# Gathers paced by their own landing: GpSimd waits for seven of a block's eight gathers before it issues the next block's

## Chip, cores and metric

The kernel runs on one core of one Trainium2 chip. The metric is the device time of that core in microseconds; the time before is 4222.16 us, the median of 3 runs (4221.87 to 4223.82).

## The reference

A graph layer over 12,500 nodes of 64 features and 412,500 edges, sorted by destination, all in float32:

```
h     = relu(layernorm(x))                              # 12500 x 64
h0    = pe @ W0 + b0                                    # 412500 x 64, from 32 edge attributes
t     = gelu(gelu(h0) @ W1 + b1) @ W2 + b2
score = (h0 + t) @ W3 + b3                              # 412500 x 64
msg   = h[src] * score                                  # a row of h gathered for each edge
out   = x + (segment_sum(msg, dst) / max(count(dst), 1)) @ Wo + bo
```

## The kernel before

**Blocks.** The edges are cut into `NB` = 403 blocks of 1024 edges, each of 8 tiles of 128 edges (the last block has 7). Five engines each run a stream over all blocks and meet at semaphores.

**TensorE** computes, for block b, the first two layers with the edges along the columns (`first`, line 415, and `second`, line 421), and the folded last layers in eight small matmuls (`last`, line 430), which leave the score of the block in PSUM and raise `score_done`. Between the two, `sums` (line 439) multiplies the messages of block b - 1 by a one-hot matrix of their destinations. In its stream the order is second(b), first(b + 1), sums(b - 1), last(b).

**ScalarE** applies the two GELUs (lines 370 and 375).

**GpSimd** fetches the rows `h[src]` of each edge: `gather` issues one indirect DMA for each tile (line 323), of 128 rows of 256 bytes, into one of `G_RING` = 16 slots of `rows`. Each raises `gathered[slot]` by 16 when it has landed. Blocks 0 to 5 (`RAW`) read `x` itself, since h isn't ready; from block 6 on they read h from a table in DRAM, and GpSimd waits for that table once (line 331). From block 16 on `gather_ahead` waits, before the gathers of block b + 16, for the message of block b (`msg_done`, line 337: the slot is free) and, in every second block, for a score 12 blocks behind the one to be gathered (`score_done`, line 340). A semaphore is raised at line 321 ahead of each block's gathers.

**VectorE** multiplies score by gathered rows (`message`, line 599), after waiting for `score_done` and for all eight gathers of the block; then it adds the window of sums of the block before to `acc` (line 701), and makes the one-hot matrix of the next block (line 591), a tensor_tensor with both inputs in SBUF.

**SyncE** loads each block's edges twice: `pair` (line 230), issued when the slot's first layer is done, and `act_in` (line 235), issued when the slot's score is done. Every eighth block it also loads indices.

**Ends.** Until about 150 us the layer norm of x is computed and h stored, the destinations' bounds are reduced and the first messages made. After block 391 the messages pause while `project_early` (line 468) multiplies the finished sums by Wo; eleven more blocks follow, and a last projection.

The wait of the messages on the gathers is

```
dve.wait_ge(score_done, b + 1)
dve.wait_ge(gathered[s % G_RING], (uses(b, G_RING) - 1) * 16 * TILES + 16 * n)
```

where `uses(b, 16)` is b // 16 + 1, and n the tiles of the block.

Of the kernel before, what the change touches and what calls it, by code (L numbers as in the profile page):

```python
# [32 lines left out]
TILES = 8  # L33
# [15 lines left out]
G_RING = 16  # L49
IDX_GROUP = 8  # L50
IDX_GROUPS = 4
LAG = 12
IN_RING = 4
RAW = 6
LN_ROWS = 25
CHUNKS = -(-NB // P)


# [13 lines left out]
def edge_gated_layer(nc, x, edges, src, dst, dst_rows, weights, out):  # L72

    with ExitStack() as ctx:
        def sb(name, shape, dt=F32):
            return ctx.enter_context(nc.sbuf_tensor(name, shape, dt))
# [4 lines left out]
        def sem(name):  # L81
            return ctx.enter_context(nc.semaphore(name))

        h_dram = nc.dram_tensor("h_rows", [N, D], F32, kind="Internal").ap()
        bounds_dram = nc.dram_tensor("block_bounds", [2, CHUNKS * P], I32, kind="Internal").ap()

# [12 lines left out]
        acc = sb("acc", [DC, N + WIN])  # L99
        ln_d = sb("ln_d", [P, 4, LN_ROWS, D])  # L100
        ln_sq = sb("ln_sq", [P, 2, LN_ROWS, D])
        ln_sum = sb("ln_sum", [P, 4, LN_ROWS])
        ln_var = sb("ln_var", [P, 4, LN_ROWS])
        ln_std = sb("ln_std", [P, 4, LN_ROWS])

        dst_i = sb("dst_i", [P, NB, TILES], I32)
        dst_rel = dst_i[:, :, :].bitcast(F32)
        rows_i = sb("rows_i", [P, 2, BLOCK], I32)
        bounds = sb("bounds", [P, 2, CHUNKS], I32)
        base_b = sb("base_b", [P, NB], I32)  # L110
# [51 lines left out]
        attr_in = [sem(f"attr_in{s}") for s in range(IN_RING)]  # L162
        idx_in = [sem(f"idx_in{q}") for q in range(IDX_GROUPS)]
        gathered = [sem(f"gathered{s}") for s in range(G_RING)]
        h0_done = sem("h0_done")
        g1_done = sem("g1_done")
        h1_done = sem("h1_done")
        g2_done = sem("g2_done")
        score_done = sem("score_done")
# [20 lines left out]
        y_nodes = out[0:N_EARLY, :].rearrange("(p c) d -> p c d", p=EP)  # L190
        LN_STEPS = NC // LN_ROWS

# [6 lines left out]
        def blocks_loop(eng, first, end, unroll, step):  # L199

            turns = (end - first) // unroll
            if turns < 2:
                turns = 0
            else:
                with eng.Fori(0, turns) as i:
                    for u in range(unroll):
                        step(i * unroll + (first + u), first + u)
            for b in range(first + turns * unroll, end):
                step(b, b)

        def uses(b, ring):

            return (b >> ring.bit_length() - 1) + 1

        def tiles_of(b):
            return LAST_TILES if isinstance(b, int) and b == NB - 1 else TILES
# [5 lines left out]
        def _(sp):  # L222
# [26 lines left out]
            sp.dma_start(dst_i[:, :, :], dst).then_inc(dst_in, 16)  # L249
            for c in range(CHUNKS):  # L250
                n = len(range(c, NB, CHUNKS))
                if c >= 2:

                    sp.wait_ge(bounds_step, 1 + 2 * (c - 1))
                sp.dma_start(rows_i[0:n, c % 2, :], dst_rows[c:NB:CHUNKS, :]
                             ).then_inc(rows_in[c % 2], 16)
# [5 lines left out]

            sp.wait_ge(bounds_step, 1 + 2 * CHUNKS)
            sp.dma_start(bounds_dram.rearrange("m (p c) -> p m c", p=P), bounds[:, :, :]
# [46 lines left out]
        @block.gpsimd  # L311
        def _(pool):
            pool.iota(iota_i[:, :], pattern=[[1, WIN]], base=0, channel_multiplier=0
                      ).then_inc(set_up, 1)

            def gather(b, s, table):
                slot, part, at = s % G_RING, s // IDX_GROUP % IDX_GROUPS, s % IDX_GROUP
                if at == 0:
                    pool.wait_ge(idx_in[part], uses(b, IDX_GROUP * IDX_GROUPS) * 16)

                pool.sem_inc(gathers_begun, 1)  # L321
                for t in range(tiles_of(b)):
                    pool.indirect_dma_start(  # L323
                        rows[:, slot, t, :], None, table,
                        bass.IndirectOffsetOnAxis(ap=idx[:, part, at, t:t + 1], axis=0),
                    ).then_inc(gathered[slot], 16)

            for b in range(RAW):
                gather(b, b, x)

            pool.wait_ge(h_out, 16 * LN_STEPS)
            for b in range(RAW, G_RING):
                gather(b, b, h_dram)

            def gather_ahead(b, s):

                pool.wait_ge(msg_done, b + 1)
                if s % 2 == 0:

                    pool.wait_ge(score_done, b + (G_RING - LAG + 1))  # L340
                gather(b + G_RING, s + G_RING, h_dram)

            blocks_loop(pool, 0, NB - G_RING, IDX_GROUP * IDX_GROUPS, gather_ahead)


# [182 lines left out]
        def _(dve):  # L528
            own = [0]

            def chained(ins):

                own[0] += 1
                ins.then_inc(ln_step, 1)
                dve.wait_ge(ln_step, own[0])
# [9 lines left out]
            def source(k):  # L545
                if k < LN_STEPS:
                    return xs[:, k * LN_ROWS:(k + 1) * LN_ROWS, :]
                n = jobs[k][0]
                flat = rows[:, 0:RAW, :, :].rearrange("p b t d -> p (b t) d")
                return flat[:, (k - LN_STEPS) * n:(k - LN_STEPS + 1) * n, :]  # L550

            def centre(k):
                n, parts = jobs[k]
                d, s = ln_d[0:parts, k % 4, 0:n, :], ln_sum[0:parts, k % 4, 0:n]
                if k < LN_STEPS:
                    dve.wait_ge(x_in[k], 16)
                else:

                    per = RAW // (len(jobs) - LN_STEPS)
                    for b in range((k - LN_STEPS) * per, (k - LN_STEPS + 1) * per):  # L560
                        dve.wait_ge(gathered[b], 16 * TILES)

                    dve.wait_ge(h_out, 16 * LN_STEPS)
                chained(dve.tensor_reduce(s, source(k), AX_X, ALU.add))
                chained(dve.tensor_scalar(s, s, 1.0 / D, None, ALU.mult))
                dve.tensor_tensor(d, source(k), s.unsqueeze(2).to_broadcast([parts, n, D]),
                                  ALU.subtract).then_inc(ln_centred, 1)
# [26 lines left out]
            def message(b, s):  # L594

                dve.wait_ge(score_done, b + 1)
                n = tiles_of(b)
                dve.wait_ge(gathered[s % G_RING], (uses(b, G_RING) - 1) * 16 * TILES + 16 * n)
                dve.tensor_tensor(msg[:, s % 2, 0:n, 0:D],  # L599
                                  ps_s[s % 2][:, 0:n * D].rearrange("p (t d) -> p t d", d=D),  # L600
                                  rows[:, s % G_RING, 0:n, :], ALU.mult).then_inc(msg_done, 1)

            def rel_of(b):
                return dst_rel[:, one(b), :].rearrange("p o t -> p (o t)")

            centre(0)
            for k in range(LN_STEPS):
                if k + 1 < LN_STEPS:
                    centre(k + 1)
                variance(k)  # L610
                finish(k)


            for c in range(CHUNKS):
                n = len(range(c, NB, CHUNKS))
# [9 lines left out]
            dve.tensor_copy(w_last[:, :], ps_s[0][0:D + DE + 1, 0:D]).then_inc(w_last_ready, 1)  # L625

            centre(LN_STEPS)
            for k in range(LN_STEPS, len(jobs)):
                if k + 1 < len(jobs):
                    centre(k + 1)  # L630
                variance(k)
                finish(k)
                if k == LN_STEPS:

                    dve.wait_ge(raw_ready, 1)
                    message(0, 0)
# [67 lines left out]
            def narrow(b, s):  # L704

                one_hot(hot[:, s % 2, :, :], rel_of(b))
                message(b, s)
# [113 lines left out]
```

## Time and profile before

| What | Value |
|---|---|
| Median of 3 runs | 4222.16 us |
| The profiled execution, its own time | 4220.49 us |
| Its span, first to last instruction | 4218.6 us |
| TensorE busy (matmul) | 3684.7 us, 87% |
| GpSimd busy | 3177.7 us, 75% |
| ScalarE busy | 986.9 us, 23% |
| VectorE busy | 708.5 us, 17% |
| Mean granted TensorE clock | 0.531 of full speed |

The profile is of one execution; its own time lies 1.89 us above its span. Busy time of an engine leaves out what its sequencer does alone (waits, register operations, the time between one instruction and the next). "Idle before" is the time in which an engine stood still ahead of an instruction, and behind the arrow stands what ended it; "issue" means that the profile shows nothing that it waited for. A q behind an engine's name (POOLq) means its sequencer. A line such as L323 is line 323 of the kernel.

### The profile page before, as it was taken

Reading aid. Unit: us, or ns where it says so; the run is one execution under the profiler, and the core shown is the slowest. Engines: PE = TensorE matmul, PEld = TensorE weight load, DVE = VectorE, ACT = ScalarE, POOL = GpSimd, SP = SyncE. Lnnn points to the kernel's source line nnn. Section 1 sums busy time; section 2 is a strip of 40 time slices with the busy share of each in tenths; the row PEclk is TensorE's granted clock in tenths of the full one; section 3 lists DMA queues with packets and bytes.
Section 4 is the critical chain, followed back from the end, with each engine's and each line's share of the span. In section 5 each row is a group of like instructions: output and inputs, shape, how many; then the busy total and the mean of one; then the engine's idle time right before and its main releaser. Section 6 shows DMA issues by size and latency. Waiting matters only on the chain.

```text
span 4218.6 us, 44240 instructions
## 1 busy us (share of the span) xinstructions
PE 3684.7 (87%) x14718; PEld 2476.2 (59%) x14719; DVE 708.5 (17%) x1345; ACT 986.9 (23%) x1329; POOL 3177.7 (75%) x3228
## 2 busy tenths in 40 slices
PE   0699899889898998899899989988999889989989
PEld 0465566566556655665566556655655666556576
DVE  3421111111111111111111111111111111111131
ACT  2332222222222222222222222222222222222212
POOL 6777777777777777777777777777777777777774
PEclk9975555555555555555555555555555555555555
DMA  3222222222222222222222222222222222222212
GB/s 117 69 63 53 50 52 51 53 51 51 51 52 52 51 52 52 51 51 52 52 51 51 54 51 51 51 53 51 51 52 53 51 51 52 53 51 51 50 41 62
DMA packets 223534, 227.46 MB, mean 54 GB/s; under 512 B 118278, under 2 KB 118407, under 8 KB 223090
## 3 DMA queue, kind: packets, MB, share of 16 engines
q0 software_dynamic: 103136, 105.82, 13.4%
q1 hardware_dynamic: 119802, 117.75, 9.6%
q10 hardware_dynamic: 520, 3.20, 0.2%
q14 instruction: 68, 0.56, 0.0%
q8 instruction: 8, 0.13, 0.0%
HBM read 220.11 MB, written 6.40 MB: 54 GB/s over the span
## 4 chain that ended last, share of the span: by engine, by line
POOL 70%; issue 22%; PE 5%; DMA 2%; SPq 1%; DVE 1%; POOLq 1%; ACT 0%; DVEq 0%; ACTq 0%
POOL rows L323 70%; DMA rows_i<-in_dst_rows 2%; SPq L225 1%; PE ps_sa L430 1%; PE ps_sb L430 1%; PE ps_h1a L468 1%; PE ps_h1b L468 1%; PE ps_wa L439 0%; PE ps_h1a L421 0%; PE ps_h0b L415 0%; PE ps_wb L439 0%; PE ps_h0a L415 0%; PE ps_h1b L421 0%; POOLq L321 0%; POOLq L340 0%
## 5 line engine op out<-in xcount | busy, mean ns | idle before, releaser
L323 POOL DMA_INDIRECT rows<-h_rows,idx x3175 | 3123.2, 984 | 976.2 <-issue 966.9
L430 PE MATMUL ps_sa<-w_last,act_in 97*128 97x64 f32 x3232 | 713.4, 413 | 69.7 <-DVE w_last L625 69.4
L430 PEld LDWEIGHTS ps_sa<-w_last,act_in 97*128 97x128 f32 x3232 | 696.0, 326 | 71.3 <-DVE w_last L625 71.0
L430 PE MATMUL ps_sb<-w_last,act_in 97*128 97x64 f32 x3216 | 711.4, 414 | 0.0
L430 PEld LDWEIGHTS ps_sb<-w_last,act_in 97*128 97x128 f32 x3216 | 694.1, 326 | 1.5 <-issue 1.5
L439 PEld LDWEIGHTS ps_wb<-ln_sq,msg 128*65 128x65 f32 x3216 | 360.5, 224 | 502.9 <-DVE msg L599 487.9
L439 PEld LDWEIGHTS ps_wa<-ln_sq,msg 128*65 128x65 f32 x3230 | 362.3, 224 | 495.3 <-DVE msg L599 480.9
L375 ACT ACTIVATE act_in<-ps_h1a,wp 64x512 f32<-64x512 f32 x404 | 276.1, 684 | 1527.0 <-PE ps_h1a L421 1521.9
L375 ACT ACTIVATE act_in<-ps_h1b,wp 64x512 f32<-64x512 f32 x402 | 274.8, 684 | 1404.5 <-PE ps_h1b L421 1399.4
L439 PE MATMUL ps_wb<-ln_sq,msg 128*65 128x64 f32 x3216 | 397.0, 315 | 196.3 <-DVE msg L599 196.3
L439 PE MATMUL ps_wa<-ln_sq,msg 128*65 128x64 f32 x3230 | 399.2, 315 | 188.9 <-DVE msg L599 188.9
L599 DVE TENSOR_TENSOR msg<-ps_sb,rows 128x512 f32<-128x512 f32 x201 | 139.0, 692 | 1655.9 <-DMA rows<-h_rows,idx 1589.8
L599 DVE TENSOR_TENSOR msg<-ps_sa,rows 128x512 f32<-128x512 f32 x202 | 139.6, 691 | 1634.5 <-DMA rows<-h_rows,idx 1566.4
L421 PE MATMUL ps_h1a<-g,wp 128*128 128x512 f32 x404 | 398.8, 1090 | 15.2 <-ACT g L370 13.5
L421 PE MATMUL ps_h1b<-g,wp 128*128 128x512 f32 x402 | 396.8, 1090 | 15.8 <-ACT g L370 15.8
L415 PE MATMUL ps_h0a<-pair,wp 64*128 64x512 f32 x404 | 409.0, 1113 | 0.0
L415 PE MATMUL ps_h0b<-pair,wp 64*128 64x512 f32 x402 | 406.0, 1111 | 0.0
L591 DVE TENSOR_TENSOR ln_sq<-dst_i,iota 128x512 f32<-128x512 f32 x403 | 277.8, 689 | 8.4 <-issue 8.4
L415 PEld LDWEIGHTS ps_h0a<-pair,wp 64*128 64x128 f32 x404 | 98.7, 303 | 295.0 <-issue 294.9
L415 PEld LDWEIGHTS ps_h0b<-pair,wp 64*128 64x128 f32 x402 | 98.0, 303 | 294.8 <-issue 294.8
L370 ACT ACTIVATE g<-ps_h0a,wp 128x512 f32<-128x512 f32 x202 | 139.2, 689 | 116.7 <-PE ps_h0a L415 116.5
L370 ACT ACTIVATE g<-ps_h0b,wp 128x512 f32<-128x512 f32 x201 | 138.3, 688 | 59.4 <-PE ps_h0b L415 58.0
(63 smaller groups left out, 711.0 us busy)
## 6 DMA issues: line engine op xcount, KB each, us to landing
pair<-in_edges SPq DMA_DIRECT2D x403, 128.0 KB
act_in<-in_edges SPq DMA_DIRECT2D x403, 128.0 KB, 2.4
rows<-h_rows,idx POOLq DMA_INDIRECT x3175, 2.5
xs<-in_x SPq DMA_DIRECT2D x4, 781.2 KB
h_rows<-ln_d ACTq DMA_DIRECT2D x4, 781.2 KB
dst_i<-in_dst SPq DMA_DIRECT2D x1, 1612.0 KB, 13.0
idx<-in_src SPq DMA_DIRECT2D x50, 32.0 KB, 2.2
out<-ln_d SPq DMA_DIRECT2D x1, 1530.0 KB
```

The source lines that it names most:

```text
L225: sp.dma_start(idx[:, part, 0:n, :], src[bass.ds(group * IDX_GROUP, n), :, :].rearrange("b p t -> p b t")).then_inc(idx_in[part], 16)
L323: pool.indirect_dma_start(rows[:, slot, t, :], None, table, bass.IndirectOffsetOnAxis(ap=idx[:, part, at, t:t + 1], axis=0),).then_inc(gat ...
L370: act.activation(g1[:, s % 2, :], ps_h0[s % 2][:, :], ACT.Gelu, bias=b0).then_inc(g1_done, 1)
L375: act.activation(act_in[0:D, s % IN_RING, g, :], ps_h1[s % 2][g * D:(g + 1) * D, :], ACT.Gelu, bias=wp[g * D:(g + 1) * D, C_B1:C_B1 + 1]). ...
L415: pe.matmul(ps_h0[s % 2][:, :], w0, pair[:, s % IN_RING, :], start=True, stop=True).then_inc(h0_done, 1)
L421: pe.matmul(ps_h1[s % 2][:, :], w1, g1[:, s % 2, :], start=True, stop=True).then_inc(h1_done, 1)
L430: mm = pe.matmul(ps_s[s % 2][:, t * D:(t + 1) * D], act_in[:, s % IN_RING, g, j * P:(j + 1) * P], w_last[:, :], start=(t == 0), stop=(t == ...
L439: last = pe.matmul(window, msg[:, s % 2, t, :], onehot[:, t, :], start=(t == 0), stop=(t == n - 1))
L468: mm = pe.matmul(ps_h1[k % 2][0:EP, j * DC:(j + 1) * DC], acc[:, c + j:c + j + (EP - 1) * NC + 1:NC], wo, start=(j == 0), stop=(j == n - 1 ...
L591: return dve.tensor_tensor(to, rel.unsqueeze(2).to_broadcast([P, TILES, WIN]), iota_tiles, ALU.is_equal)
L599: dve.tensor_tensor(msg[:, s % 2, 0:n, 0:D], ps_s[s % 2][:, 0:n * D].rearrange("p (t d) -> p t d", d=D), rows[:, s % G_RING, 0:n, :], ALU. ...
```

## The change

The wait on the score 12 blocks back is dropped. In its place GpSimd, ahead of the gathers of every block but the first, waits until the first seven gathers of the block before have landed. For that the count of landings is split: the gathers of tiles 0 to 6 raise `gathered[slot]`, that of tile 7 raises a new semaphore `gathered_end[slot]`, and VectorE waits for both. The ring keeps its 16 slots, and the wait for the free slot stays.

```
-LAG = 12
+PACED = 7
...
+        gathered_end = [sem(f"gathered_end{s}") for s in range(G_RING)]
...
+                if s > 0:
+
+                    pool.wait_ge(gathered[(s - 1) % G_RING],
+                                 uses(b - 1, G_RING) * 16 * PACED)
+
                 pool.sem_inc(gathers_begun, 1)
                 for t in range(tiles_of(b)):
                     pool.indirect_dma_start(
                         rows[:, slot, t, :], None, table,
                         bass.IndirectOffsetOnAxis(ap=idx[:, part, at, t:t + 1], axis=0),
-                    ).then_inc(gathered[slot], 16)
+                    ).then_inc(gathered[slot] if t < PACED else gathered_end[slot], 16)
...
                 pool.wait_ge(msg_done, b + 1)
-                if s % 2 == 0:
-
-                    pool.wait_ge(score_done, b + (G_RING - LAG + 1))
                 gather(b + G_RING, s + G_RING, h_dram)
...
-                        dve.wait_ge(gathered[b], 16 * TILES)
+                        dve.wait_ge(gathered[b], 16 * PACED)
+                        dve.wait_ge(gathered_end[b], 16 * (TILES - PACED))
...
-                dve.wait_ge(gathered[s % G_RING], (uses(b, G_RING) - 1) * 16 * TILES + 16 * n)
+                dve.wait_ge(gathered[s % G_RING], uses(b, G_RING) * 16 * PACED)
+                if n > PACED:
+                    dve.wait_ge(gathered_end[s % G_RING],
+                                (uses(b, G_RING) - 1) * 16 * (TILES - PACED) + 16 * (n - PACED))
```

## Rows read from the trace of the kernel before

**Rows 1.** The page: span, busy time by engine, granted clock in 40 slices.

```profile
span 4218.6 us, 44240 instructions
...
PE 3684.7 (87%) x14718; PEld 2476.2 (59%) x14719; DVE 708.5 (17%) x1345; ACT 986.9 (23%) x1329; POOL 3177.7 (75%) x3228
...
PEclk9975555555555555555555555555555555555555
```

**Rows 2.** The page: the chain that ended last, shares by engine.

```profile
POOL 70%; issue 22%; PE 5%; DMA 2%; SPq 1%; DVE 1%; POOLq 1%; ACT 0%; DVEq 0%; ACTq 0%
```

**Rows 3.** Waits, whole span: us in total, times, longest us.

```profile
DVE msg L599 <- DMA rows<-h_rows,idx: 3156.2, 371, 8.9
POOL rows L323 <- issue: 981.3, 3220, 0.3
```

**Rows 4.** Timeline 2000 to 2031 us: start, us, engine, line, [idle before].

```profile
2002.16 0.95 POOL L323 DMA_INDIRECT rows<-h_rows,idx  x1 [0.30 <-issue]
2003.41 0.94 POOL L323 DMA_INDIRECT rows<-h_rows,idx  x1 [0.30 <-issue]
...
2005.82 0.69 DVE L599 TENSOR_TENSOR msg<-ps_sb,rows 128x512 f32<-128x512 f32 x1 [8.52 <-DMA rows<-h_rows,idx]
...
2006.87 0.69 DVE L591 TENSOR_TENSOR ln_sq<-dst_i,iota 128x512 f32<-128x512 f32 x1
2007.16 1.22 POOL L323 DMA_INDIRECT rows<-h_rows,idx  x1 [0.30 <-issue]
...
2009.93 0.95 POOL L323 DMA_INDIRECT rows<-h_rows,idx  x1 [0.30 <-issue]
...
2012.03 0.32 SPq L235 DMA_DIRECT2D act_in<-in_edges  x1
2012.43 0.94 POOL L323 DMA_INDIRECT rows<-h_rows,idx  x1 [0.30 <-issue]
2012.61 0.47 SPq L230 DMA_DIRECT2D pair<-in_edges  x1
...
2027.67 0.94 POOL L323 DMA_INDIRECT rows<-h_rows,idx  x1 [0.30 <-issue]
2027.91 0.69 DVE L591 TENSOR_TENSOR ln_sq<-dst_i,iota 128x512 f32<-128x512 f32 x1 [0.32 <-issue]
```

**Rows 5.** Tile rows, 245 to 4060 us: its gathers and their time to landing.

```profile
L323 POOL DMA_INDIRECT rows<-h_rows,idx x2969: 940/944/1440, 245.0 to 4059.3; - x198
...
DMA to landing us min/median/max: 2.3/2.4/3.2
```

**Rows 6.** DMA issues, 2073.9 to 2074.5 and 2084.2 to 2085 us: last number is landing.

```profile
rows<-h_rows,idx POOLq DMA_INDIRECT x1, 2.9
...
rows<-h_rows,idx POOLq DMA_INDIRECT x1, 2.3
```

**Rows 7.** Line 321, 80 to 85 us, and the timeline of GpSimd there.

```profile
L321 POOLq EVENT_SEMAPHORE  x2: 17/17/17, 80.6 to 84.7; - x2
...
81.34 0.94 POOL L323 DMA_INDIRECT rows<-h_rows,idx  x1 [8.96 <-DMA h_rows<-ln_d]
```

**Rows 8.** Line 321, 2.9 to 3.1 us, and the first gather in the timeline.

```profile
L321 POOLq EVENT_SEMAPHORE  x1: 17/17/17, 3.0 to 3.0; - x1
...
3.96 1.09 POOL L323 DMA_INDIRECT rows<-in_x,idx  x1 [2.93 <-DMA idx<-in_src]
```

**Rows 9.** Tile rows, 88 to 100 us: time to landing of ten gathers.

```profile
DMA to landing us min/median/max: 3.3/3.4/5.0
```

**Rows 10.** Timeline, VectorE, 4000 to 4219 us: messages of blocks 392, 401 and 402.

```profile
4118.48 0.69 DVE L599 TENSOR_TENSOR msg<-ps_sa,rows 128x512 f32<-128x512 f32 x1 [8.79 <-PE ps_sa L430]
...
4201.10 0.69 DVE L599 TENSOR_TENSOR msg<-ps_sb,rows 128x512 f32<-128x512 f32 x1 [7.55 <-PE ps_sb L430]
...
4206.46 0.63 DVE L599 TENSOR_TENSOR msg<-ps_sa,rows 128x448 f32<-128x448 f32 x1 [3.72 <-PE ps_sa L430]
```

**Rows 11.** Timeline, GpSimd, 4000 to 4219 us: the last gather.

```profile
4170.89 0.94 POOL L323 DMA_INDIRECT rows<-h_rows,idx  x1 [0.30 <-issue]
```

## The prediction

> **What bounds the kernel now.** I read the page first. TensorE has the largest busy share, 87% against GpSimd's 75% [rows 1], but the chain that ended last runs over GpSimd for 70% and over "issue" for 22% [rows 2]: the issue of gathers, one behind the other, sets the end, and TensorE is busy only because its granted clock is 0.5 of full speed, which is 1.2 GHz, from the fourth of 40 slices on [rows 1]. The waits say the same: VectorE waits 3156 us in 371 messages for gathered rows to land, while GpSimd waits for nothing but the 0.30 us between one gather and the next [rows 3]. So neither of the waits at lines 337 and 340 ever holds it.
>
> The timeline gives the cycle. A gather takes 0.94 us and the next starts 0.30 us later: the starts at 2009.93 and 2012.43 are two steps of 1.25 us apart [rows 4]. The gathers that start at 2002.16 and 2003.41 are the seventh and eighth of one block, and the message of that block starts at 2005.82, 2.41 us after the eighth: that is its landing. There is thus no stock of gathered blocks at all, though the ring has 16 slots. One gather in a block takes 1.22 us, the third: it starts at 2007.16, while the one-hot of line 591 runs from 2006.87 to 2007.56, and loses 0.28 us. From 245.0 to 4059.3 us there are 2969 gathers, so the period of a block is 8 x (4059.3 - 245.0) / 2968 = 10.28 us [rows 5], which is 8 x 1.25 + 0.28. TensorE, where it is the bound, needs (4201.10 - 4118.48) / 9 = 9.18 us for one [rows 10].
>
> After block 391 the messages pause for the projection (that of 391 can start at 4059.3 + 2.4, the next is at 4118.48, 57 us later), and the gathers run on: the last starts at 4170.89 [rows 11], its message follows at 4206.46 [rows 10]. The last eleven blocks are TensorE's and have 33 us to spare. What counts is 371 periods of 10.28 us, and the stretch before 245 us.
>
> **What the change removes.** The wait at line 340 never held anything [rows 3]; its register operation lies inside the 0.30 us in which the engine pauses anyway, and pauses of 0.30 us are all alike with and without it. I take 0; the bound is a tenth of a microsecond off the pause in every second block, 0.05 x 371 = 19 us gained. VectorE gets one more wait for a message, on a count that has been reached by then: a few hundredths, off the chain, since GpSimd never waits for the message 16 blocks back.
>
> **What it adds.** Call T the start of a block's seventh gather. The eighth starts at T + 1.25 and ends at T + 2.19; the next block's first started at T + 2.50. Now three things come in line.
>
> First the landing of the seventh. The median of all gathers is 2.4 us, between 2.3 and 3.2 [rows 5]. The seventh is a special one: the loads of act_in and pair are issued at 2012.03 and 2012.61, beside a seventh gather at 2012.43 [rows 4], and such a one (2073.84) landed after 2.9 us, while another (2084.17) took 2.3 [rows 6]. So the bounds are 2.3 and 2.9. The loads follow the message: they are issued 6.21 and 6.79 us after it, and the message starts at T + 3.66. That puts the second at T + 10.45. In a period near 10.9 it falls 0.45 us ahead of the next seventh gather and not 0.18 behind, so that most of its packets are through when those of the gather come. I take 2.5.
>
> Then the way from the landing to the next gather. Today GpSimd's sequencer runs far ahead of the engine: in the stretch after the h table is stored it passes line 321 for one block at 80.6 and for the next at 84.7, eight gathers handed over in 4.1 us, 0.51 us each, when the engine has started three [rows 7]. A wait between blocks is therefore met long before the engine gets there, and costs nothing. A wait for the block's own seventh gather can't be met ahead: the queue runs dry. What a dry queue costs can be seen once: line 321 at 80.6, the first gather behind it at 81.34, so 0.75 us. The lower bound is the ordinary pause, 0.30 [rows 3], if the handing over could overlap; the upper 0.96, from line 321 at 3.0 to the very first gather at 3.96 [rows 8]. I take 0.75, since it is the same code after the same kind of wait, on an engine that has run before.
>
> Last the one-hot. It starts 1.05 us after the message, at T + 4.71, and ends at T + 5.40. The first gather of the next block now starts at T + 2.5 + 0.75 = T + 3.25, the second at T + 4.50, the third at T + 5.75. The third is past it, so the 0.28 us are given back. The second starts 0.21 us before the one-hot; the gather of 2027.67 with a one-hot 0.24 us behind lost nothing [rows 4]. But the margin is thin: where the landing takes 0.2 us more, the second is caught and waits about 0.5 us. I take 0.15 us in the mean; the bounds are 0 and 0.5.
>
> The Trainium skill, page SBUF — State Buffer, section Who interferes with whom, says that a VectorE instruction with two SBUF inputs contends with a GpSimd instruction that reads SBUF, and infers that descriptor generation is not held by a tensor_tensor. The trace shows that it is held here, by 0.28 us. By that inference there would be neither the 0.28 us nor the 0.15, and the new period would be 10.75 us.
>
> The new period: six steps 7.50 + landing 2.50 + restart 0.75 + one-hot 0.15 = 10.90 us, against 10.28: 0.62 us more. Times 371: 230 us.
>
> The Trainium skill, page DMA: Bandwidth & Descriptors, section Anatomy of one DMA, puts a GpSimd DMA at about 2.0 us fixed plus bytes over 436 GB/s, an estimate of 2.08 us for 32 KB, most of it the wait for the write's receipt, and says that semaphore waits happen on the issuing sequencer before dispatch. That speaks against a change that puts this receipt into the issue chain. The trace has 2.4 us from the gather's start; by 2.08 the period would be 10.48.
>
> **The start.** Blocks 0 to 19 are gathered before 245 us. Landings take longer there, 3.3 to 5.0 us in ten gathers from 88 us [rows 9]. By 5 us a block costs 7.50 + 5.0 + 0.75 = 13.25, 3.3 more than 10. Blocks 0 to 5 have about 9 us to spare (GpSimd waits 8.96 us for h [rows 7]), so five of these steps leave some 8 us; two or three more steps before about 120 us add 8, and eleven of the common kind 7. I take 25 us, between 5 and 45. The tail keeps its cover: eleven periods 0.62 longer take 7 of its 33 us.
>
> Sum, against the profiled execution's own time, 4220.5 us: 4220.5 + 230 + 25 = 4475.5. The median of the runs is 1.7 us higher, which changes nothing; I say 4476 us, 6% slower.
>
> **Rivals.** *Hidden behind the eighth gather (faster or no change).* If the hand-over after the wait costs only the ordinary pause, the next gather starts at T + 2.3 + 0.3 = T + 2.6, nearly when it does now, and the one-hot's stall mostly ends before the third gather: 7.5 + 2.3 + 0.3 = 10.10, so 4220.5 - 0.18 x 371 + 10 = 4164. It decides from where landing and restart together are under 2.72 us. For it: the wait is met 0.1 to 0.7 us after the eighth gather's end, a short gap. Against it: the hand-over alone is 0.51 us [rows 7]. With 2.4 + 0.3 and 0.1 of stall it gives 10.3 and 4240, near no change.
>
> *Partly hidden.* Landing 2.35, restart 0.51 (the hand-over alone), no stall: 10.36; 4220.5 + 30 + 20 = 4270.
>
> *Caught both times.* The loads still meet the seventh gather (2.9) and the one-hot the second (0.4): 7.5 + 2.9 + 0.75 + 0.4 = 11.55, 4220.5 + 471 + 35 = 4727. Against it: a period that long moves the loads 1.1 us ahead of the seventh gather, out of its way, so it undoes its own cause.
>
> *The clock.* TensorE is busy 90% of a period at 1.2 GHz (9.18 of 10.28), afterwards 84%. The granted clock fell early and never rose again [rows 1]. If it did rise to 2.4 GHz, score and loads would come earlier, the seventh gather land in 2.4: 7.5 + 2.4 + 0.75 = 10.65, 4245.5 + 0.37 x 371 = 4383. This I count with the forecast.
>
> **Chances.** What the measurement can tell from no change is about 0.2%, 8 us. The forecast (exposed restart, period 10.5 to 11.3, 4245.5 + 82 to 4245.5 + 379, or 4320 to 4640): 0.78. Caught both times, above 4640: 0.10. Partly hidden, 4231 to 4320: 0.06. Hidden: 0.06, of which 0.03 within 0.2% and 0.03 faster. So slower 0.94, same 0.03, faster 0.03. The range leaves out both hidden cases and most of the caught one, and reaches from 4340 (period 10.54) to 4660 (11.40).
>
> **What the profile would show.** Idle of GpSimd ahead of the first gather of each block, 0.9 to 1.2 us, ended by the landing of rows and not by "issue"; 0.30 us elsewhere. Line 321 no more than 0.8 us before a block's first gather. Third gathers back at 0.94 us. Act_in and pair loads 0.4 to 1.1 us before the seventh gather. First gather of block 6 near 90 us instead of 81.34. TensorE at about 84% of a period, VectorE still waiting for gathered rows. I am wrong if the pause ahead of first gathers stays near 0.5 us (restart overlaps), or if many second gathers take over 1.3 us (one-hot).

## Result

The changed kernel takes 4494.99 us (median of 8 runs, 4492.63 to 4500.63) against 4222.2 us before (8 runs, 4221.45 to 4223.82): a ratio of 1.0647, with a 95% interval of 1.0636 to 1.0659. It is 6.5% slower. The forecast was 4476 us, range 4340 to 4660.

The page of the profile after has these lines (the third is the chain that ended last, with the share of each engine; the profiled execution took 4489.71 us itself):

```profile
span 4487.7 us, 44808 instructions
...
PE 3706.7 (83%) x14718; PEld 2490.4 (55%) x14719; DVE 710.2 (16%) x1345; ACT 986.4 (22%) x1329; POOL 3079.2 (69%) x3228
...
POOL 47%; issue 25%; DMA 21%; PE 3%; POOLq 1%; DVE 0%; DVEq 0%
```

Against [rows 1, 2] GpSimd is less busy and not more (69% for 75%), and a new member has come into the chain: the landing of DMAs, 21%. The waits of the changed kernel, for GpSimd alone (us in total, times, longest us):

```profile
POOL rows L329 <- issue: 888.0, 2835, 3.5
...
POOL rows L329 <- DMA rows<-h_rows,idx: 457.7, 382, 5.0
...
POOL rows L329 <- DMA rows<-in_x,idx: 20.9, 5, 7.6
```

In [rows 3] it waited for nothing but issue. Now 387 of its gathers are released by the landing of rows. A stretch of the timeline (start, us, engine, line; the gather is line 329, the message 606, the one-hot 595, the window's addition 708):

```profile
2000.52 0.94 POOL L329 DMA_INDIRECT rows<-h_rows,idx  x1 [0.30 <-issue]
...
2001.77 0.94 POOL L329 DMA_INDIRECT rows<-h_rows,idx  x1 [0.31 <-issue]
...
2003.86 0.94 POOL L329 DMA_INDIRECT rows<-h_rows,idx  x1 [1.15 <-DMA rows<-h_rows,idx]
2004.16 0.69 DVE L606 TENSOR_TENSOR msg<-ps_sa,rows 128x512 f32<-128x512 f32 x1 [8.76 <-DMA rows<-h_rows,idx]
...
2005.11 0.94 POOL L329 DMA_INDIRECT rows<-h_rows,idx  x1 [0.31 <-issue]
2005.23 0.69 DVE L595 TENSOR_TENSOR ln_sq<-dst_i,iota 128x512 f32<-128x512 f32 x1
2006.36 0.94 POOL L329 DMA_INDIRECT rows<-h_rows,idx  x1 [0.30 <-issue]
...
2010.38 0.32 SPq L236 DMA_DIRECT2D act_in<-in_edges  x1
2010.90 0.47 SPq L231 DMA_DIRECT2D pair<-in_edges  x1
2011.34 0.94 POOL L329 DMA_INDIRECT rows<-h_rows,idx  x1 [0.30 <-issue]
```

and the chain over the same block (start, us, what; line 327 is the raise of the counter, which carries the wait):

```profile
2000.52 2.45 DMA rows<-h_rows,idx
2002.97 0.02 issue
2002.99 0.02 POOLq L327
2003.01 0.86 issue
2003.86 0.94 POOL rows L329
```

This is the whole change in five lines. The seventh gather starts at 2000.52 and lands 2.45 us later. The eighth, from 2001.77, is over at 2002.71, and the engine stands still. At 2002.99 the sequencer goes on (called the release from here on), and 0.87 us pass before the first gather of the next block starts. Before the change that gather started 2.50 us after the seventh, now 3.34. The third gather (2006.36) is back at 0.94 us: the one-hot that held it in [rows 4] now starts 0.12 us behind the second one and holds none here.

The gathers of the tile rows between 245 and 4328 us, with their landings, answer to [rows 5]:

```profile
L329 POOL DMA_INDIRECT rows<-h_rows,idx x2989: 938/944/1464, 245.3 to 4327.7; - x200
...
DMA to landing us min/median/max: 2.3/2.4/3.2
```

From the eighth gather of block 20 to that of block 391, 273.3 to 4328.95 us, a period, the time from one block to the next, is 10.93 us (10.28 before). So 371 x 0.651 = 241 us come from the periods, and 273.3 - 245.0 = 28 us from the start: 269.6, of the 269.1 by which the spans differ.

### The profile page after: what moved, and what is told of

The parts are those of the page before. It is cut to its first block, busy times and chain, and to the rows that moved or that the text cites. A ratio compares the mean times of both kernels' runs of the same rounds, so it can differ in the third digit from the quotient of the medians.

```text
span 4487.7 us, 44808 instructions
## 1 busy us (share of the span) xinstructions
PE 3706.7 (83%) x14718; PEld 2490.4 (55%) x14719; DVE 710.2 (16%) x1345; ACT 986.4 (22%) x1329; POOL 3079.2 (69%) x3228
## 4 chain that ended last, share of the span: by engine, by line
POOL 47%; issue 25%; DMA 21%; PE 3%; POOLq 1%; DVE 0%; DVEq 0%
POOL rows L329 47%; DMA rows<-h_rows,idx 21%; PE ps_h1a L471 0%; PE ps_h1b L471 0%; PE ps_sa L433 0%; PE ps_sb L433 0%; POOLq L324 0%; PE ps_wb L442 0%; PE ps_h1a L424 0%; PE ps_wa L442 0%; PE ps_h0a L418 0%; PE ps_h0b L418 0%; PE ps_h1b L424 0%; POOLq L327 0%; PE ps_h1a L482 0%
## 5 line engine op out<-in xcount | busy, mean ns | idle before, releaser
L329 POOL DMA_INDIRECT rows<-h_rows,idx x3175 | 3026.7, 953 | 1332.7 <-issue 875.0
```

The source lines that it names most:

```text
L329: pool.indirect_dma_start(rows[:, slot, t, :], None, table, bass.IndirectOffsetOnAxis(ap=idx[:, part, at, t:t + 1], axis=0),).then_inc(gat ...
```

## Experiments

The experiments ran on three chips; each ratio is to the kernel before on the same chip (its medians there: 4223.6 us for the first four experiments, 4229.3 for the next four, 4231.4 for the last two). The expectations start from 4222, so 7 us of a difference to them belong to the chip in the second four. "Block 20's eighth gather" is compared with 245.0 us in the kernel before. Means and medians over blocks are over blocks 30 to 379.

**The wait one block further back.** Does the loss come from having a wait and a split count at all, or from how near the wait lies?

```
-                if s > 0:
-                    pool.wait_ge(gathered[(s - 1) % G_RING],
-                                 uses(b - 1, G_RING) * 16 * PACED)
+                if s > 1:
+                    pool.wait_ge(gathered[(s - 2) % G_RING],
+                                 uses(b - 2, G_RING) * 16 * PACED)
```

> The wait is for the first seven gathers of block b - 2 in place of b - 1; the split of the count and the second semaphore stay. Theory (the landing of the seventh gather plus the restart of a queue that ran dry, 2.5 + 0.9 us in place of a start 2.5 us after the seventh): these gathers have landed some 10 us before, so the queue never runs dry: 10.28 us a block, 4222 us, third gathers stalled again. Rival (the split count, the extra waits or the pacing as such cost time): well above, 4300 or more.

Measured: 4221.41 us, ratio 0.9994 (0.9984 to 1.0004), a period of 10.29 us. The wait, the second semaphore and the count in two parts cost nothing. All of the loss is in how late the awaited landing comes.

**Six gathers awaited in place of seven**

```
-PACED = 7
+PACED = 6
```

> As the changed kernel, but the wait is for the first six gathers of block b - 1. Theory: the sixth lands 2.4 to 2.8 us after its start, which is 1.2 to 1.5 us after the start T of the seventh, and with the restart of 0.9 the next block's first gather could start at T + 2.1 to T + 2.45, ahead of the T + 2.50 of before: period 10.28, and only the start of the kernel, where landings take 5 us, costs some 10 us: 4225 to 4245. Rival (each block that the sequencer may not run ahead of costs the same, whichever gather it waits for): near 4490.

Measured: 4237.8 us, ratio 1.0034 (1.0023 to 1.0046). The period is 10.29 us again, and the eighth gather of block 20 starts 12 us later than before. One gather more of cover, 1.25 us, removes the whole loss of the steady part, though the sequencer is held within one block just the same. The rival that the holding itself costs is out. GpSimd's waits in this kernel:

```profile
POOL rows L329 <- issue: 962.7, 3133, 4.5
...
POOL rows L329 <- DMA rows<-h_rows,idx: 28.8, 81, 2.4
```

Next to the 457.7 us above nothing is left; 79 of the 81 are the ordinary pause of 0.30 us.

**All eight awaited**

```
-PACED = 7
+PACED = 8
...
-                        dve.wait_ge(gathered_end[b], 16 * (TILES - PACED))
...
-                dve.wait_ge(gathered[s % G_RING], uses(b, G_RING) * 16 * PACED)
+                dve.wait_ge(gathered[s % G_RING], (uses(b, G_RING) - 1) * 16 * PACED + 16 * n)
```

> As the changed kernel, but the wait is for all eight gathers of block b - 1. Theory: no gather covers the wait: the next block starts at T + 1.25 + 2.45 + 0.88 = T + 4.57, the period is 7.49 + 4.57 = 12.06 us, 1.78 over before; with the start 4220 + 371 x 1.78 + 50 = 4930. Rival (the cost of 270 us is one for a drained queue, whatever the landing): near 4500. Rival (loads that meet the last awaited gather make the landing long): the loads fall 2 us ahead of it here, so the landing would be 2.4 and no more.

Measured: 4889.26 us, ratio 1.1572 (1.1553 to 1.1592), period 11.94 us. Its chain:

```profile
2003.51 2.42 DMA rows<-h_rows,idx
2005.93 0.02 issue
2005.96 0.02 POOLq L327
2005.97 0.73 issue
2006.70 0.94 POOL rows L329
```

The eighth gather starts at 2003.51; the landing takes 2.42 us, as expected with the loads well ahead (the load of pair is issued 2.75 us before the awaited gather, in the median), and the next block starts 3.19 us after it. The expectation was 41 us too high mostly because it took 0.88 us for the restart, the time from release to the next gather; here it is 0.75, the figure of [rows 7].

**The score's wait alone taken away**

```
-                if s % 2 == 0:
-
-                    pool.wait_ge(score_done, b + (G_RING - LAG + 1))
```

> The kernel before without the wait on the score 12 blocks back, nothing in its place. All theories: 4222 us, since GpSimd never waited there. If that wait had kept the gathers in a good phase to the loads or the one-hot, it would be slower by 0.1 to 0.4 us a block, 4260 to 4370.

Measured: 4223.35 us, ratio 0.9999 (0.9989 to 1.0009). The removed part of the change is worth nothing, in either direction.

**Small loads beside the gathers**

```
-                load_pair(b + IN_RING, s + IN_RING)
+                load_pair(b + IN_RING, s + IN_RING, 16)
...
-                load_attr(b + IN_RING, s + IN_RING)
+                load_attr(b + IN_RING, s + IN_RING, 16)
```

(the third argument is the number of edges fetched of each half).

> The changed kernel, but from block 4 on the loads of pair and act_in fetch 16 of the 512 edges of a half block each, so that later blocks compute on old edge attributes; all issues and waits stay. Theory: of the 2.5 us that the awaited seventh gather takes to land, 0.1 is the loads' doing, and so are the few stalls of second gathers: landing 2.41, period 7.49 + 2.41 + 0.03 + 0.87 = 10.80, 4495 - 0.13 x 371 = 4445. Rival (the loads are what makes the wait expensive): back near 4222.

Measured: 4458.64 us, ratio 1.0544 (1.0529 to 1.0559): 36 us under the changed kernel in medians, by the ratios 43 us, where 50 were expected. The period is 10.85 us; the sequencer is released 2.46 us after the seventh gather's start in the mean, for 2.52. So the loads are at most a sixth of the loss, not its main cause.

**The wait behind the first gather**

```
                 for t in range(tiles_of(b)):
+                    if t == 1 and s > 0:
+                        pool.wait_ge(gathered[(s - 1) % G_RING],
+                                     uses(b - 1, G_RING) * 16 * PACED)
+                        pool.sem_inc(gathers_begun, 1)
```

> The changed kernel with the same wait moved behind the first gather of the block: gather 1 is handed over at once, gathers 2 to 8 wait for the seven of block b - 1 (one more raise of the counter of line 327 carries the wait). Theory: release at T + 2.5, restart 0.87, so the second gather could start at T + 3.4, ahead of its old T + 3.75: nothing is exposed; period 10.28, with some 12 us more at the start: 4237. Rival (the wait for one's own landing costs in itself): near 4490.

Measured: 4261.59 us, ratio 1.0074 (1.0059 to 1.0088), 25 us over the expectation, 7 of them the chip's. Most of the loss is gone, so the same wait with one more gather of cover is nearly free. Not wholly, and the timeline and the chain say why:

```profile
2007.23 0.32 SPq L236 DMA_DIRECT2D act_in<-in_edges  x1
2007.78 0.94 POOL L328 DMA_INDIRECT rows<-h_rows,idx  x1 [0.30 <-issue]
2007.78 0.47 SPq L231 DMA_DIRECT2D pair<-in_edges  x1
...
2010.28 0.94 POOL L328 DMA_INDIRECT rows<-h_rows,idx  x1 [0.30 <-issue]
...
2011.80 0.94 POOL L328 DMA_INDIRECT rows<-h_rows,idx  x1 [0.57 <-issue]
```

```profile
2010.28 0.51 POOL rows L328
2010.79 1.00 issue
2011.80 0.94 POOL rows L328
```

With the old period the loads are beside the seventh gather again (2007.23 and 2007.78, beside 2007.78), and it lands late: the sequencer goes on at 2010.79, 3.0 us after the gather's start (median over the blocks 3.00), and the second gather starts 1.02 us later. That is T + 4.0 where T + 3.75 would be free. The pause of 0.57 us in place of 0.30 is put down to issue, but it is this wait. Part of it comes back, since the third gather is then held less by the one-hot (its mean is 1.07 us for 1.24); the period is 10.36 us.

**The one-hot earlier, in the kernel before and in the changed one.** This tests the reading of the 0.28 us in the third gather, which decides how much the added wait gives back.

```
                 def step(b, s):
-                    narrow(b, s)
+                    message(b, s)
+                    one_hot(hot[:, (s + 1) % 2, :, :], rel_of(b + 1))
                     add_window(b - 1, s - 1)
```

(with the one-hot of block 2 made ahead of the loop, and the last block without one).

> The kernel before; VectorE makes the one-hot of block b + 1 right behind the message of b, ahead of the window's addition and not behind it, so it starts 0.3 us earlier. Theory (a gather is held when it starts while the one-hot runs, until 0.12 us before its end): the one-hot ends 3.82 us after the start of the eighth gather, the third gather of the next block starts at 3.74, so the stall of 0.28 us a block goes: period 10.00, 4222 - 0.28 x 371 = 4118. Rival (the 0.28 us belongs to the third gather for another reason, or moves to another one): 4222.

Measured: 4112.8 us, ratio 0.9751 (0.9724 to 0.9779), period 9.99 us: 2.5% faster than the kernel before. Four of the six runs took 4111 to 4113 us, two 4142 and 4145; those two have no trace, so why stays open. Even they are 2% faster. Its timeline:

```profile
2004.77 0.69 DVE L599 TENSOR_TENSOR msg<-ps_sa,rows 128x512 f32<-128x512 f32 x1 [8.55 <-DMA rows<-h_rows,idx]
...
2005.38 0.68 DVE L591 TENSOR_TENSOR ln_sq<-dst_i,iota 128x512 f32<-128x512 f32 x1
...
2005.98 0.21 DVE L701 TENSOR_TENSOR acc<-acc,ps_wb 65x64 f32 x1
2006.02 0.94 POOL L323 DMA_INDIRECT rows<-h_rows,idx  x1 [0.30 <-issue]
```

The one-hot ends at 2006.06, 0.04 us after the third gather has started, and that gather takes 0.94 us.

> The same exchange in the changed kernel. Theory: there the one-hot started 0.12 us behind the second gather and held nothing; 0.3 us earlier it starts 0.2 us ahead of it and holds it for 0.35 to 0.4 us in nearly every block: period 11.2, 4495 + 0.28 x 371 = 4600. Rival (the stall is not set by where the one-hot lies): 4495.

Measured: 4557.69 us, ratio 1.0777 (1.0761 to 1.0793): slower than the changed kernel (1.0647), by the same edit that made the kernel before faster. In its timeline the second gather is the one that starts during the one-hot:

```profile
2008.57 0.68 DVE L595 TENSOR_TENSOR ln_sq<-dst_i,iota 128x512 f32<-128x512 f32 x1
...
2008.83 1.25 POOL L329 DMA_INDIRECT rows<-h_rows,idx  x1 [0.31 <-issue]
```

The groups of gathers between 2000 and 3000 us (busy us, mean ns) show the stall in both pairs. First the kernel with the exchange in before (the mean before is 979), then the changed kernel, then the changed kernel with the exchange:

```profile
L323 POOL DMA_INDIRECT rows<-h_rows,idx x802 | 756.8, 944 | 244.4 <-issue 244.1 <-PE ps_sa L430 0.3
```

```profile
L329 POOL DMA_INDIRECT rows<-h_rows,idx x733 | 694.4, 947 | 306.8 <-issue 200.2 <-DMA rows<-h_rows,idx 106.6
```

```profile
L329 POOL DMA_INDIRECT rows<-h_rows,idx x721 | 704.0, 976 | 297.6 <-issue 196.9 <-DMA rows<-h_rows,idx 100.7
```

The exchange takes 35 ns off a mean gather in the one kernel, and adds 29 ns in the other. The expectation for the last one was 42 us too high: the second gather is held 0.26 us in the mean and not 0.38, because the one-hot starts 0.29 us ahead of it (median), not 0.2.

**The wait in one part of the blocks only**

```
-                if s > 0:
+                if s >= G_RING:
```

> The changed kernel with the wait for seven gathers only from block 16 on; the first 16 blocks are gathered as before. Theory: the cost falls into two terms, some 28 us of the first 20 blocks (landings of 5 us beside the bulk loads) and 0.65 us a block behind; here the first goes and 375 x 0.65 = 244 us stay: 4222 + 244 = 4466. Rival (the blocks gathered later give part of the start back, since TensorE has not caught up): still near 4490.

Measured: 4488.18 us, ratio 1.0605 (1.0587 to 1.0622), 257 us over the kernel before on that chip, 13 more than expected: the period was 11.00 us there, with a landing 0.03 us longer than in the changed kernel's own profile, and more second gathers held (49 of 350, for 35).

```
-                if s > 0:
+                if 0 < s < G_RING:
```

> The other part: the wait for seven gathers in blocks 1 to 15 only, none from block 16 on. Theory: the start's term alone, 28 us less the five blocks of 0.65 us that are not in it: 4222 + 25 = 4247. Rival (from block 16 on GpSimd catches the delay up, since it has 16 slots): 4222. It can't by the theory, since it issues without a pause either way.

Measured: 4249.11 us, ratio 1.0043 (1.0026 to 1.0059), 18 us over the kernel before, 7 less than expected. The eighth gather of block 20 starts at 266.7 us, for 245.0, and from there the period is 10.30 us. The two parts together, 6.05% + 0.43% = 6.48%, are the whole (6.47%). The 16 slots of the ring give nothing back of a late start of the gathers.

## Why the prediction held

**The bound.** It was GpSimd's issue of gathers, and it still is GpSimd's chain, now with one landing a block in it; TensorE is busy 3455 of 4084 us (85%, 84% was foretold) in the steady part.

**The removed wait** is worth nothing: shown by the run without it.

**The added wait.** The forecast's period was 10.90 us, the measured one 10.93. Its terms:

| Term, us | Forecast | Measured |
|---|---|---|
| six steps to the seventh gather | 7.50 | 7.49 |
| seventh gather to release | 2.50 | 2.52 |
| release to next gather | 0.75 | 0.88 |
| one-hot in the second gather | 0.15 | 0.04 |

Two terms were off, in opposite directions, and cancel but for 0.02 us: the restart came from one case, [rows 7], and is 0.87 us in nearly every block here, beyond the 0.8 us given as a sign; the one-hot holds only 35 of 350 second gathers. That the sum comes within 0.03 us is luck; the terms themselves were within 0.13. The step that matters, that a wait met far ahead of the engine costs nothing and one on the block's own landing exposes landing and restart, is shown from three sides: the wait one block back is free, six awaited is free in the steady part, eight awaited costs 1.66 us a block. The foretold sign is there too: GpSimd is idle 1.19 us (median; 0.9 to 1.2 foretold) ahead of a block's first gather.

**The loads beside the seventh gather.** The later one was foretold 0.45 us ahead of it and lies 0.43 us ahead (median); the median landing of the seventh gather is 2.45 us, for 2.87 in the kernel before. What happens when they don't move away is seen with the wait behind the first gather: 3.0 us.

**The start** cost 28 us for the 25 assumed. By the eighth gather of block 20, 22 of them are there in the run with the early blocks alone, and 5 in the run with the wait from block 16 on. Between 88 and 100 us the changed kernel's tile rows have a landing of 4.9 us, where [rows 9] had a median of 3.4, and block 6 began at 93.5 us, for 90.

```profile
93.52 0.94 POOL L329 DMA_INDIRECT rows<-h_rows,idx  x1 [3.54 <-issue]
```

**The tail** kept its cover, as foretold: the last gather starts at 4448.50, its message at 4476.20 (the same view as [rows 10, 11]), so 25 of 33 us are left.

```profile
4448.50 0.94 POOL L329 DMA_INDIRECT rows<-h_rows,idx  x1 [0.30 <-issue]
```

```profile
4476.20 0.62 DVE L606 TENSOR_TENSOR msg<-ps_sa,rows 128x448 f32<-128x448 f32 x1 [3.77 <-PE ps_sa L433]
```

**The rivals.** Hidden behind the eighth gather: no; landing and restart are 3.40 us together, and 2.72 was the point from which it decided. With one more gather of cover it is what happens. Partly hidden: no; the restart is 0.87 us and not 0.51. Caught both times: no; the loads have moved ahead, as said. The clock: the granted clock is 0.50 from 245 to 4329 us, so it didn't rise.

The inference of the Trainium skill, page SBUF — State Buffer, section Who interferes with whom, that a tensor_tensor doesn't hold descriptor generation, isn't borne out: the two runs with the one-hot moved show its hold come and go. That a VectorE instruction with two SBUF inputs contends with a GpSimd instruction that reads SBUF, as the same section says, agrees with them.

## What to carry to other kernels

Price a wait by where it is met, not by what it waits for. Where an engine's sequencer runs ahead, a wait that is met while enough work is still queued is free; the same wait one step nearer costs the landing plus a restart, less what is still queued. Then look for what runs beside: here the gain was not in the pacing at all but in the order of another engine's work, 2.5% for one call made 0.3 us earlier. And because the two engines keep in step, the same move made the paced kernel slower.

## What the runs showed of the hardware

**The restart has several prices.** From the release to the gather's start: 0.75 us with eight awaited (the engine has been still for 1.5 us), 0.87 us with seven (still for 0.3 us in the median), 1.02 us behind a first gather that runs on for another 0.44 us (median). Each value is the same to 2 ns in at least 280 of 350 blocks, and 0.87 holds whether the engine had been still for 0.1 or for 0.5 us. What sets it is open.

**How a one-hot holds a gather.** Over 350 blocks of the changed kernel, a second gather takes 0.94 to 0.96 us whenever the one-hot starts after it, and also in the 26 blocks where the one-hot starts at most 0.040 us before it; from 0.041 us on it is held, 1.46 us (4 blocks), 1.44 us where the one-hot starts 0.05 to 0.10 us before it (12 blocks), and 1.17 us where it starts 0.30 to 0.35 us before (3 blocks): as if it did its own 0.94 us from 0.12 us before the one-hot's end on. It is the start that counts; a gather under way is not touched. The 35 blocks counted as held are these.

**A clock row can mislead.** In the profile of the kernel with the wait one block back (and in those with six awaited and without the score's wait) the granted clock reads 1.00 throughout, but the first layer's matmuls between 2000 and 3000 us have the length that they have in the kernel before at 0.50, 1138 ns in the median; at 1.00 in that kernel, between 190 and 240 us, it was 641. The windows' row (length, busy time of PE, PEld, DVE, ACT and POOL, granted clock, DMA share, GB/s) and the line's, for the wait one block back:

```profile
2000.00:3000.00 1000.00, 900.36 (x3513) 601.88 (x3512) 148.13 (x292) 231.22 (x316) 762.89 (x779) 1.00 0.23 52
```

```profile
L418 PE MATMUL ps_h0b<-pair,wp x98: 1057/1138/1220, 2006.4 to 2994.2; 64*128 64x512 f32 x98
```

By the durations TensorE ran at its lower level, 1.2 GHz, there too. It did so from its start (no first layer's matmul before 240 us is shorter than 1057 ns, where the kernel before has 589), and so fell behind: from 245 to 1000 us the messages of that run wait for scores 80 times, for once in the kernel before.

```profile
DVE msg L606 <- PE ps_sb L433: 296.6, 40, 7.4
DVE msg L606 <- PE ps_sa L433: 295.4, 40, 7.4
```

The time doesn't change (ratio 0.9994): the gathers go on at their own pace, and when block 20's message starts, seven later blocks lie gathered in the ring. That is where its slots are of use.
